# Splitting the later layers' last weight rows in the first eight periods, with two layers' results kept in DRAM

**Trace summary.** How to read it: one execution, slowest core, us unless ns; L and a number is a source line. 1 busy time by engine, 2 the same in 40 slices (tenths; PEclk the granted TensorE clock), 3 DMA queues, 4 the chain that set the end, 5 groups by cost and what they waited for, 6 DMA issues and landing times.

```text
span 615.4 us, 20001 instructions
## 1 busy us (share of the span) xinstructions
PE 536.7 (87%) x6463; PEld 375.4 (61%) x6464; DVE 476.3 (77%) x1478; ACT 458.3 (74%) x1127; POOL 387.7 (63%) x1100
## 2 busy tenths in 40 slices
PE   7457868998998989889999899899899989998986
PEld 2124546676666656666667667667666666666764
DVE  2645676787988999999778788888898999987431
ACT  1026557888988878888888788789888888887762
POOL 3344443556666777776666755566878898977450
PEclk8757878999999999999999999999999999999998
DMA  8846577777675537655656557655655446343200
GB/s 236 265 106 140 146 143 144 183 143 154 145 129 106 123 96 146 151 139 116 129 128 122 111 129 171 132 118 129 121 96 116 94 101 101 53 82 66 57 21 19
DMA packets 162555, 75.50 MB, mean 123 GB/s; under 512 B 138634, under 2 KB 160266, under 8 KB 162454
## 3 DMA queue, kind: packets, MB, share of 16 engines
q1 hardware_dynamic: 160630, 72.04, 55.3%
q10 hardware_dynamic: 1824, 2.19, 1.1%
HBM read 38.47 MB, written 1.40 MB: 65 GB/s over the span
## 4 chain that ended last, share of the span: by engine, by line
DVE 32%; DMA 19%; PE 19%; issue 14%; POOL 10%; ACT 4%; DVEq 1%; SPq 1%; ACTq 0%; POOLq 0%
DMA qkT<-stack 16%; DVE mx L1276 13%; PE bank L790 3%; PE bank L768 2%; PE bank L698 2%; PE bank L658 2%; POOL stack L1539 2%; DVE stack L1268 1%; PE bank L644 1%; DVE qy L1256 1%; DVE gated L1358 1%; PE bank L681 1%; DVE qss L1181 1%; PE bank L734 1%; POOL qy L1530 1%
## 5 line engine op out<-in xcount | busy, mean ns | idle before, releaser
L1276 DVE TENSOR_REDUCE mx<-bank 128x4 f32<-128x512 f32 x256 | 161.0, 680 | 21.9 <-PE bank L658 21.6
L932 ACT ACTIVATE e<-bank 128x512 f32<-128x512 f32 x256 | 136.7, 594 | 37.4 <-PE bank L681 36.2
L1539 POOL TENSOR_TENSOR stack<-rem,stack 128x144 bf16<-128x144 f32 x128 | 57.1, 457 | 54.6 <-ACT stack L918 54.6
L768 PE MATMUL bank<-h2A,wa 128*128 128x256 f32 x256 | 79.7, 400 | 1.5 <-ACT h2A L958 1.5
L790 PE MATMUL bank<-w,gT 128*128 128x144 f32 x512 | 78.2, 295 | 0.0
L698 PE MATMUL bank<-e,v 128*32 128x128 f32 x2048 | 71.0, 280 | 0.1
L644 PE MATMUL bank<-wa,hA 128*128 128x432 f32 x128 | 66.3, 602 | 3.7 <-ACT hB L876 1.7
L790 PEld LDWEIGHTS bank<-w,gT 128*128 128x128 f32 x512 | 68.6, 192 | 0.8
L658 PE MATMUL bank<-qkT 60*128 60x128 bf16 x1024 | 42.5, 224 | 25.9 <-DMA qkT<-stack 21.9
L681 PE MATMUL bank<-qkT 63*128 63x128 bf16 x1024 | 47.9, 219 | 17.5 <-DVE mx L1276 10.2
L681 PEld LDWEIGHTS bank<-qkT 63*128 63x128 bf16 x1024 | 31.6, 94 | 49.1 <-issue 42.5
(11 more groups left out here) (150 smaller groups left out, 1348.1 us busy)
## 6 DMA issues: line engine op xcount, KB each, us to landing
mod<-mod_scratch SPq DMA_DIRECT2D x60, 432.0 KB, 3.8
wa<-in_wcat SPq DMA_DIRECT2D x4, 576.0 KB, 5.2
qkT<-mT SPq DMA_DIRECT2D x128, 6.0 KB
ws_raw<-in_wlast SPq DMA_DIRECT2D x4, 445.5 KB
mod<-in_wcat SPq DMA_DIRECT2D x4, 432.0 KB, 6.5
mod<-mod_scratch ACTq DMA_DIRECT2D x4, 432.0 KB, 5.6
w<-in_w2cat SPq DMA_DIRECT2D x4, 360.0 KB, 5.9
out_x<-x SPq DMA_DIRECT2D x8, 144.0 KB, 1.9
```

What stands on the lines that cost most here:

```text
L768: pe.matmul(dst, wa[:, w, cols], h2A[:, par, :], start=True, stop=False)
L932: act.activation(e[:, par, g * GRP:(g + 1) * GRP, :], bank[K_BANK[par][g]][:], ACT.Exp, scale=float(D) ** -0.5).then_inc(e_rdy[g], 1)
L1276: dve.tensor_reduce(mx[:, par, g * GRP:(g + 1) * GRP], bank[S_BANK[par][g]][:].rearrange("p (h k) -> p h k", k=T), AX_X, ALU.max).then_inc ...
L1539: pool.tensor_tensor(slots[:, of, k, 0:D], heads(rem[:, par, :])[:, of, :], slots[:, of, 3, 0:D], ALU.subtract).then_inc((x3q_rdy, x3k_rdy ...
```

**Timings so far.**

| what | us |
|---|---|
| time, median of 3 runs | 618.0 (614.7 to 618.6) |
| the profiled execution: its own time | 617.15 |
| the profiled execution: span | 615.4 |
| busy over the span: PE, DVE, ACT, POOL | 536.7 (87%), 476.3 (77%), 458.3 (74%), 387.7 (63%) |
| chain that ended last, shares | DVE 32%, DMA 19%, PE 19%, issue 14%, POOL 10% |
| filling, 20 to 60: PE and DVE busy | 22.9 and 21.8 of 40 |
| layer 1, 200 to 245: PE and DVE busy | 40.8 and 43.3 of 45 |
| layer 2, 330 to 395: PE and DVE busy | 59.8 and 52.4 of 65 |
| layer 3's centring of the raw rows, two steps on DVE (at 311.1 and 327.3) | 0.44 and 0.45 |
| starts of the first cast: layers 0, 1, 2, 3 | 15.3, 52.1, 206.0, 343.2 |
| idle of DVE before its first maxima (at 43.0), ended by TensorE's scores | 2.43 |

**Task.**

```
for l in range(4):                                  # layers 1 and 3 normalise q and k as well
    shift1, scale1, gate1, shift2, scale2, gate2 = split(silu(c) @ W_ada[l] + b_ada[l], 6)
    h = norm(x) * (1 + scale1) + shift1
    q, k, v = heads(h @ W_qkv[l] + b_qkv[l])        # 16 heads of 9 channels
    x = x + gate1 * (softmax(q k^T / 3) v @ W_proj[l] + b_proj[l])
    h = norm(x) * (1 + scale2) + shift2
    x = x + gate2 * (gelu(h @ W_fc1[l] + b_fc1[l]) @ W_fc2[l] + b_fc2[l])
```

**Patch.** Layers 2 and 3 are split first (in the order 0, 2, 3, 1), two steps in most periods. Layer 2's steps come in periods 1 and 2, layer 3's centring of the raw rows in period 2, its steps in 3 and 4, and layer 1's in 5 to 7. The results of layers 2 and 3 pass through the `ws` buffer of the odd layers and are stored in a DRAM tensor of bf16; with the other weights of layer 2 or 3 they are loaded from there when the buffer is free. SyncE waits for each of the two results in period 2 and 4 before it stores them.

```diff
-WS_AT = (0, 3, 12, 20)
+WS_ORDER = 0, 2, 3, 1
+WS_STEPS = {1: ((1, 0), (1, 1)), 2: ((1, 2), (1, 3)), 3: ((2, 0), (2, 1)), 4: ((2, 2), (2, 3)),
+            5: ((3, 0),), 6: ((3, 1),), 7: ((3, 2), (3, 3))}
...
+    split_ws = nc.dram_tensor("split_ws", (2, KS, SCOLS), BF16, kind="Internal").ap()
...
-        def load_ws(eng, l):
-            eng.dma_start(ws_raw[:], wlast[l]).then_inc(ld_ws, 16)
+        def load_ws(eng, n):
+            eng.dma_start(ws_raw[:], wlast[WS_ORDER[n]]).then_inc(ld_ws, 16)
...
+            def keep_ws(n):
+
+                sp.wait_ge(ws_kept, n)
+                sp.dma_start(split_ws[n - 1], ws[:, 1, :]).then_inc(kept_out, 16)
...
-                if t == 0:
-                    next_ws(1)
-                elif t == 3:
+                if t < 2:
+                    next_ws(t + 1)
+                elif t == 2:
+                    keep_ws(1)
+                elif t == 4:
+                    next_ws(3)
+                    keep_ws(2)
+                if t == 3:
                     sp.wait_ge(mod_out[1], 32 * (L - 1))
...
                 if is_pair(p) and p % PAIRS == PAIRS - 1 and p // PAIRS + 2 < L:
+                    l = p // PAIRS + 2
                     sp.wait_ge(fc2_pe, p + 1)
-                    load_w(sp, p // PAIRS + 2)
+                    if l == 2:
+                        sp.wait_ge(kept_out, 32)
+                    sp.dma_start(ws[:, l % 2, :], split_ws[l - 2]).then_inc(ld_ws, 16)
+                    load_w(sp, l)
...
-                if t in (WS_AT[1] + 3, WS_AT[2] + 3):
-                    next_ws(2 if t == WS_AT[1] + 3 else 3)
...
-                    pe.wait_ge(ws_rdy, l + 1)
+                    if l < 2:
+                        pe.wait_ge(ws_rdy, l + 1)
+                    else:
+                        pe.wait_ge(ld_ws, 16 * (L + l - 1))
...
-                    if l >= 2:
-                        dve.wait_ge(fc1_pe[FC - 1], PAIRS * (l - 1))
-                    masked(ws[:, l % 2, :], 1, ws_tmp[:], ws_rdy)
+                    ge(dve, kept_out, 16 * (n - 1))
+                    masked(ws[:, l > 0, :], 1, ws_tmp[:], ws_kept if l >= 2 else ws_rdy)
...
-                for l in range(1, L):
-                    if 0 <= t - WS_AT[l] < 4:
-                        split_weights(l, t - WS_AT[l])
-                if 0 <= WS_AT[3] - 1 - t < 2:
-                    centre_weights(t - WS_AT[3] + 2)
+                for n, step in WS_STEPS.get(t, ()):
+                    split_weights(n, step)
+                if t == 2:
+                    centre_weights(0)
+                    centre_weights(1)
```

More of the change, by code:

```diff
@@ L180, in build @@
         ws_step, ws_rdy, cen_sum, cen_raw, cen_wa = sems("ws_step", "ws_rdy", "cen_sum", "cen_raw", "cen_wa")
+        ws_kept, kept_out = sems("ws_kept", "kept_out")
         hs_mid, hs_dve, hs_mul, hs_pool, bs1, bs_r1, bs2_, bs_rdy = sems(
@@ L296, in _, with next_ws @@
                 load_x(sp, q)
-            def next_ws(l):
-                sp.wait_ge(ws_step, 3 * l - 1)
-                load_ws(sp, l)
+            def next_ws(n):
+                sp.wait_ge(ws_step, 3 * n - 1)
+                load_ws(sp, n)
+            def keep_ws(n):
+                sp.wait_ge(ws_kept, n)
+                sp.dma_start(split_ws[n - 1], ws[:, 1, :]).then_inc(kept_out, 16)
             sp.wait_ge(ada_mod, 2)
@@ L1049, in conditioning, with split_weights @@
                                   ).then_inc(ada_mod, 1)
-            def split_weights(l, step):
+            def split_weights(n, step):
                 def masked(to, mask, rest, done):
@@ L1055, in masked @@
                                              op0=ALU.mult, op1=ALU.add).then_inc(done, 1)
+                l = WS_ORDER[n]
                 if step == 0:
-                    dve.wait_ge(ld_ws, 16 * (l + 1))
+                    dve.wait_ge(ld_ws, 16 * (n + 1))
                     if l == 3:
@@ L1061, in split_weights @@
                 elif step == 1:
-                    dve.wait_ge(ws_step, 3 * l + 1)
+                    dve.wait_ge(ws_step, 3 * n + 1)
                     masked(ws_tmp[:], 0, ws_raw[:], ws_step)
                 elif step == 2:
-                    dve.wait_ge(ws_step, 3 * l + 2)
+                    dve.wait_ge(ws_step, 3 * n + 2)
                     dve.tensor_copy(ws_part[:], ws_tmp[:]).then_inc(ws_step, 1)
                 else:
-                    dve.wait_ge(ws_step, 3 * l + 3)
-                    if l >= 2:
-                        dve.wait_ge(fc1_pe[FC - 1], PAIRS * (l - 1))
-                    masked(ws[:, l % 2, :], 1, ws_tmp[:], ws_rdy)
+                    dve.wait_ge(ws_step, 3 * n + 3)
+                    ge(dve, kept_out, 16 * (n - 1))
+                    masked(ws[:, l > 0, :], 1, ws_tmp[:], ws_kept if l >= 2 else ws_rdy)
             def centre_weights(step):
@@ L1077, in centre_weights @@
                 if step == 0:
-                    dve.wait_ge(ld_ws, 16 * L)
+                    dve.wait_ge(ld_ws, 16 * (WS_ORDER.index(3) + 1))
                 elif step == 2:
```

**Outcome.** New time over old: 1.0054, so slower.

The change makes the kernel slower by half a per cent: 620.3 us against 616.75 us (medians of 20 runs each), ratio 1.0054 with a 95% interval of 1.0031 to 1.0077, so 1.9 to 4.7 us. No change was forecast, with 617 us and a range of 611.5 to 621.5; the time lies in the range, on the side that was not forecast.

A forecast was written before the change was run, and what follows sets the result against it. The prediction took DVE to bound layer 1, TensorE to be fuller in layer 2, and latencies to set the filling. It summed -5.4 us and +4.5 us to about -1 us from 618.0: 617 us, range 611.5 to 621.5.

The forecast's parts named there:

- The first term: Layers 1 and 2: 9.5 us of DVE work leave them, counted as 5.4 us given back.
- The second: Filling: moved DVE work costs 4.5 us, 3 us in period 2 and 1.5 us for periods 3, 4, 7 and SyncE's waits.
- The gain in layers 1 and 2: Layer 1, bounded by DVE, gives back about 3.9 us; layer 2, where TensorE is fuller, 1.5 of 5.2 us.
- Period 2's path: Period 2: two steps and centring, 3.1 us, precede the statistics that GpSimd's root and the transposing DMA follow; 3 us lost.
- the lump: Periods 3, 4 and 7 get 1.4, 0.75 and 2.2 us more; with SyncE's store waits counted as 1.5 us.
- the way to end slower: Filling: raw loads and stores stretch two transposing DMAs from 5.17 to 8.9 us, adding 7 us: 624 us; slower by over 1%: 0.12.

**Why the prediction was wrong.**

The change was expected to give back 5.4 us in layers 1 and 2 and to cost 4.5 us in the filling: 3 us in period 2, and 1.5 us for periods 3, 4 and 7 and SyncE's waits. The first term held. The second put the steps of period 1 at nothing, which cost 2.0 us, and the load of layer 3's stored rows in period 22, 2.6 us in the profiled execution, was missing altogether. Periods 1 to 10 lost 4.6 us in that execution, close to the 4.5, but that is luck: the parts were others, and two more kernels with all the steps lost 3.3 and 7.9 us there.

**The main cause.** The split steps of layers 2 and 3, moved to periods 1 to 4, cost some 3 to 5 us in the filling, and without them the kernel is not slower. With these steps cut from 1152 columns to 8, and all loads and stores left in place, the kernel took 615.0 us, ratio 0.9970 (0.9937 to 1.0004) to the kernel before, where the change as made took 620.3 us, ratio 1.0054 (1.0031 to 1.0077): 0.84 points, 5.2 us (2.7 to 7.7). With the load of layer 3's stored rows left out on both sides, the same cut moved the ratio from 1.0023 (0.9988 to 1.0058) to 0.9975 (0.9945 to 1.0005): 3.0 us (0.1 to 5.8). Without the raw load and the store of period 4, but with all the steps, it was still 1.0041 (1.0011 to 1.0071). The traces show where the time goes for period 1 alone; where the rest of the 3 to 5 us lies stays open.

**The gain in layers 1 and 2 was right in sum.** DVE was said to bound layer 1 (3.9 us) and TensorE layer 2 (1.5 of 5.2 us). DVE makes a certain copy (`stack<-stack`) in every period; its lag behind the kernel before falls from 5.70 us in period 11 to 2.44 in period 16, and from 2.67 in period 17 to 0.39 in period 22: 3.3 and 2.3 us, 5.3 in all between periods 11 and 22. Four other kernels with the early splits show 4.8 to 6.0 us over the same periods (a fifth, in an execution of 621.7 us, 3.1), and the kernel before with only a load added in period 22 shows 0.0. Layer 1 was set too high, since its period without a step was taken from the shortest one (16.9 us; after the change periods take 17.1 to 17.7), and layer 2 too low.

**Period 2's path was read rightly, period 1 was not counted.** The prediction put 3 us on period 2, by the path from DVE's statistics over GpSimd's root to the transposing DMA. That path was measured so: GpSimd waits 4.98 us for the statistics instead of 2.00, and the DMA is issued that much later; as it takes 4.29 us instead of 5.17, 2.1 us of it reach the next period. But the path was not all: with the steps cut to 8 columns the DMA goes out earlier and takes 5.47 to 7.05 us in three kernels, and period 2 still costs 2.22, 0.65 and 2.15 us. What replaces the wait there is a longer transfer, and the forecast had no term for that. The same path runs through period 1 as well, where the first two steps stand ahead of the statistics too, and there the prediction counted nothing. GpSimd waited 4.98 instead of 1.70 us, and DVE's copy (`stack<-stack`) fell 2.0 us further behind; in two more kernels with all the steps it was 1.6 and 1.8 us, in three with these steps cut 0.1 us at most. Part of it is a wait that was not foreseen either: DVE stands 1.06 us until the raw rows of layer 2 have landed.

**Period 7 alone takes up the lump that it was put into.** Periods 3, 4 and 7 and SyncE's waits for the stores were put at 1.5 us, mostly covered by idle time of DVE. In period 7 the two steps of layer 1 (0.75 and 1.42 us) make the period 2.2 us longer in the changed kernel's trace. Where the kernel before has 0.62 us of idle ahead of the gate at line 1358, the gate now follows the split with none:

```profile
126.49 1.42 DVE L1073 SCALAR_TENSOR_TENSOR ws<-ws_part,part_mask,ws_tmp 99x1152 bf16<-99x1152 bf16 x1
...
128.10 0.52 DVE L1377 TENSOR_TENSOR gated<-bank,mod 128x144 f32<-128x144 f32 x2
```

Cutting these two steps in addition moved the time from 0.9970 to 0.9958 (0.9922 to 0.9994), which does not resolve 2 us; in its trace the period is 0.71 us longer, and the kernel before, run with only a load added in period 22, already shows 0.60 us from one execution to another. So 1 to 1.5 us of the 2.2 are the two steps'. Whether idle time covered the steps of periods 3 to 6, as expected, is not shown: the lag goes from 5.24 to 3.48 us, but in the kernel before it moves by 2.1 us over the same periods between two executions.

**The load of layer 3's stored rows was not counted.** It goes out in period 22 ahead of the weights, and a transposing DMA stands behind them all. In the profiled execution that DMA takes 7.64 us where it took 5.97, TensorE runs dry, and its granted clock falls to 0.52 and 0.62 (from 390 to 394); the copies of periods 23 and 24 fall 2.6 us back. With that load left out they lose nothing. In four traces with the load that DMA takes 7.36 to 8.04 us, in two without it 6.34 and 6.46. The prediction did name such a stretch as the way to end slower, but looked for it in the filling. In this execution the changed kernel's transposing DMAs there were no longer than before (4.29, 7.75 and 6.73 us on its chain for 5.17, 8.89 and 7.57); in the kernel without layer 3's load, which is the same in the filling, two took 9.38 and 8.08 us. So that rival was no empty one. What the load costs on average stays open: without it the changed kernel's ratio is 1.0023 (0.9988 to 1.0058), with the steps cut there is no difference (0.9975 and 0.9970), and the kernel before stays where it is with such a load (1.0013, 0.9985 to 1.0042).

Added up over the profiled execution, 1.1 us before the pipeline, 4.6 in periods 1 to 10, -5.3 in layers 1 and 2, 2.6 behind the load, -0.9 in layer 3 and 1.4 at the end make the 3.4 us between the two spans. The first and the last of these differ by as much from one kernel's execution to another's, and the first is no part of the change. In the times the loss is 3.3 us (1.9 to 4.7), where -1 us was forecast; how it divides on average between the steps, the load and the filling's transfers is not settled further. The 617 us were also counted from 618.0 us, and the kernel before took 616.75 us in 20 runs.

**What to carry to other kernels.**

A filling stage in which every engine is half idle is not free room: its length is a chain of waits, and work placed ahead of an instruction on that chain can cost most of its length: here 2.0 us for 2.2 us of steps in period 1, a cost that went with the steps. Taking work off the chain does not always shorten it: with the 3.1 us of steps in period 2 cut, a longer transfer kept 0.65 to 2.2 us of its loss. Follow each moved instruction to what stands behind it on its own engine and who waits for that, for every place it is moved to, not only the one with the most work. A result that is made early and kept in DRAM adds a load where it is used, and what counts there is which transfer of the chain is queued behind it (here one of 7.4 to 8.0 us instead of 6.3 to 6.5).

**What the runs showed of the hardware.**

TensorE's granted clock fell in the middle of a busy stretch after one wait for a DMA: from 386 to 388 it was busy for 0.48 us of 2, and from 390 to 394 the clock was 0.52 and 0.62. On the chain a pair of products at line 663 takes 1.26 us there and 0.73 us at 372, so by an estimate from these clocks the 4 us hold 1.7 us less of work than at the full clock. A fall does not follow each such wait: at the same place the clock fell to 0.59 and 0.56, and to 0.54 and 0.60, in two more kernels with the load, but stayed at 1.00 in a third, where TensorE was busy for 0.53 us from 386 to 388. The falls agree with the Trainium skill (TensorE: Matmul & The Clock Gate, What's actually happening), by which the throttled clock is the default and activity releases it.

The transposing DMA of one batch takes a time that goes with when it is issued: the same transfer between periods 2 and 3 took 5.17 us in both kernels with the late splits (issued at 42.4 and 42.7), 4.25 to 4.32 us in the three with all the early steps (at 47.7 to 48.8), and 7.05, 5.47 and 6.98 us in the three with the steps cut (at 43.5, 43.7 and 43.1). While it ran, the core's DMA engines moved 222 to 229, 127 to 136 and 197 to 248 GB/s, so it was shortest where they had least else to move. In the Trainium skill (DMA: Bandwidth & Descriptors, Issuing engines are not separate DMA queues) DMAs run on the same 16 engines and interleave, whichever engine started them; the 1.7 us by which the DMA behind layer 3's load was longer agrees with that.
